# A graph network on one core: the edge list ordered by one ranking and one permutation instead of two of each

## The chip, the cores and the metric

One core of a Trainium2 chip runs the whole program in one launch. The metric is the device time of one execution in microseconds (us). The kernel before takes 5645.24 us, the median of 3 runs (5640.21 to 5648.77).

## The reference

3125 nodes with 128 features each, and 50000 edges (`src`, `dst`, a type 0 to 7). Four networks run one after the other on the same nodes, each followed by a residual sum and a layer norm:

```python
# GAT, four layers of 4 heads x 32 channels; a self-loop is added for every node
h = (x @ W).reshape(n, 4, 32)
e = leaky_relu(alpha_src[src] + alpha_dst[dst], 0.2)
alpha = softmax of e over the edges with the same dst
out = segment_sum(h[src] * alpha, dst) + bias
# relational: mean over the edges with the same src of (x @ W[type])[dst], layer norm, + x @ W_self
# mean of x[dst] over the edges with the same src, two products, row norm
# mean of x[src] over the edges with the same dst, concatenated with x, one product
```

So the edges are needed in two orders: grouped by target (with the self-loops; attention and the last layer) and grouped by source (the two in between).

## The kernel before

The 3125 nodes stand as 25 groups of 125. All later stages take edges in *chunks* of 128: edges of one target group only, so that a one-hot matrix of 128 edges by 125 places times the gathered rows adds a chunk into that group's sums in PSUM. The stage in question builds these chunk lists on the device, ahead of everything else (`order_edges`). Its input is the edge list as 125 partitions by 400 columns, "place of an edge" is `chunk` and `lane`, and a list is a tile `[lane, chunk]`.

`place` ranks edges by a digit (a stable counting sort step): block 1 makes one-hot `marks` (L227), counts them by matmuls (L250) and takes the counts by ScalarE (L259); block 2 sums the counts along the columns by a scan; block 3 spreads the starts by GpSimd and, where the digit has 125 values (`many`), by ScalarE (L369, L381), ranks by matmuls (L399, L403) and picks each edge's rank on VectorE (L332, L336); block 4 splits the position in chunk and lane.

`permute` brings values into their places without any memory scatter: for each of the columns VectorE makes two one-hot tiles times a value (`to_lane`, L473) and one one-hot over chunks (`to_chunk`, L475), and TensorE multiplies them into two PSUM tiles (L492). Beside this GpSimd scatters the list by source: for each of the 400 columns one indirect DMA (L457) writes 125 pairs of 8 bytes to the DRAM tensor `by_source`; ScalarE stages index and pairs 8 columns at a time (L438, L439).

`order_edges` calls: `place` by the source's group (400 columns, 25 digits), `target_keys`, `place` by the target's place within its group (432 columns with the self-loops, 125 digits), `permute` with the scatters of columns 0 to 207, a block that rebuilds the keys, `place` by the target's group (25 digits), `permute` with the scatters of columns 208 to 399. A last block stores `tself_list` and two rows of `sgroup`.

Then `load_attention` and `prepare_attention`, `transposed_lists` (which builds the segment masks `m_first`, `m_pen`, ... from the list), four `attention_layer`s and the other networks. In an attention layer GpSimd gathers 440 chunks (L915) while VectorE, ScalarE and TensorE work them off in blocks of 8.

The program is a row of `nc.Block()`s; within one each engine has its own queue and they meet through semaphores only. A `Fori` is a loop in hardware, a Python `for` is written out.

Of the kernel before, what the change touches and what calls it, by code (L numbers as in the profile page):

```python
# [15 lines left out]
L = 125  # L16
# [17 lines left out]
CIN = up(G + CE, BODY)  # L34
# [17 lines left out]
BESIDE = 26  # L52
# [44 lines left out]
def constants(k):  # L97

    nc = k.nc
    with nc.Block() as block:  # L100
        @block.gpsimd
        def _(pool):
# [12 lines left out]
            ch(pool, nc.gpsimd.tensor_copy(k.before16[:, :], k.before[:, :]))  # L115

# [17 lines left out]
def read_edges(k, src, dst, kind):  # L134

    nc = k.nc
    with nc.Block() as block:
# [11 lines left out]
        @block.gpsimd  # L149
        def _(pool):  # L150

            nc.gpsimd.iota(k.dst[0:LP, 0:G], [[L, G]], base=0, channel_multiplier=1,
                           allow_small_or_imprecise_dtypes=True).then_inc(k.pool_done.sem, 1)

        @block.vector
        def _(dve):
            ch = k.dve_step
            fill = slice(G + CE, CIN)
            real = slice(G, G + CE)
            dve.wait_ge(k.pool_done.sem, k.pool_done.at(1))  # L160
            dve.wait_ge(k.loaded.sem, k.loaded.at(48))
            nc.vector.memset(k.dst[0:LP, fill], 0.0)
            nc.vector.tensor_copy(k.dst[0:LP, real], k.raw[:, 1, :])
            nc.vector.tensor_copy(k.src[0:LP, real], k.raw[:, 0, :])
            ch(dve, nc.vector.tensor_copy(k.kind[0:LP, real], k.raw[:, 2, :]))

            out = slice(0, CE)
            split(k, dve, k.src[0:LP, real], k.key[0:LP, out], k.t0[0:LP, out], CE)
            ch(dve, nc.vector.memset(k.key[0:LP, CE:CMID], -1.0))
            ch(dve, nc.vector.scalar_tensor_tensor(k.t0[0:LP, out], k.kind[0:LP, real], 128.0, k.t0[0:LP, out],  # L170
                                                   ALU.mult, ALU.add))
            ch(dve, nc.vector.tensor_scalar(k.pair[:, :, 0], k.t0[0:LP, out], 1.0, None, ALU.add))
            ch(dve, nc.vector.tensor_copy(k.pair[:, :, 1], k.dst[0:LP, real]))
    k.loaded.base += 48
    k.stored.base += 64
    k.pool_done.base += 1


def target_keys(k):

    nc = k.nc
    fill = slice(G + CE, CIN)
    real = slice(G, G + CE)
    with nc.Block() as block:
        @block.vector
        def _(dve):
# [4 lines left out]
            split(k, dve, k.dst[0:LP, 0:CIN], k.t0[0:LP, 0:CIN], k.key[0:LP, 0:CIN], CIN)  # L191
            ch(dve, nc.vector.memset(k.key[0:LP, fill], -1.0))

            nc.vector.tensor_scalar(k.va[0:LP, 0:CIN], k.dst[0:LP, 0:CIN], MID, None, ALU.subtract)
            nc.vector.tensor_scalar(k.vb[0:LP, real], k.src[0:LP, real], MID, None, ALU.subtract)
            ch(dve, nc.vector.memset(k.vb[0:LP, 0:G], SELF))
            ch(dve, nc.vector.memset(k.va[0:LP, fill], 0.0))
            ch(dve, nc.vector.memset(k.vb[0:LP, fill], 0.0))


def place(k, parts, cols, digits, width, padded, chunks=0, group_row=None):
# [16 lines left out]
    many = digits > P // 2  # L218

    def marks(t, h):  # L220

        size = width * digits
        where = bass.ds((2 * t + h) * size, size) if many else slice(h * size, (h + 1) * size)
        return k.marks[0:parts, where].rearrange("p (b d) -> p b d", d=digits)
# [6 lines left out]
    with nc.Block() as block:  # L231
        @block.vector
        def _(dve):
            with dve.Fori(0, turns) as t:
                for h in range(2):
                    if not many:

                        dve.wait_ge(k.summed.sem, 2 * t + (k.summed.base + h + 1))
                    one_hots(t, h)
# [80 lines left out]
    pool_steps = 1 if many else 2  # L320
# [18 lines left out]
    with nc.Block() as block:  # L339
        @block.vector  # L340
        def _(dve):
            dve.sem_inc(k.marks_free.sem, 2)
            dve.sem_inc(k.dve_done.sem, 2)
            if many:
                with dve.Fori(0, turns) as t:
                    for h in range(2):
                        pick(dve, t, h)
            else:
                one_hots(0, 0)
                with dve.Fori(0, turns - 1) as t:  # L350
                    for h in range(2):

                        dve.wait_ge(k.marks_free.sem, 2 * t + (k.marks_free.base + h + 2))
                        one_hots(t + h, 1 - h)
                        pick(dve, t, h)
                dve.wait_ge(k.marks_free.sem, k.marks_free.at(2 * turns))
                one_hots(turns - 1, 1)
                for h in range(2):
                    pick(dve, turns - 1, h)
# [13 lines left out]
        if many:  # L373
            @block.scalar
            def _(act):
                with act.Fori(0, turns) as t:
                    for h in range(2):
                        act.wait_ge(k.pe_done.sem, 2 * t + (k.pe_done.base + h + 1))
                        act.sem_inc(k.act_turn.sem, 1)
                        for b in range(width):  # L380
                            last = nc.scalar.activation(begin[h][0][:, b, :], k.ident[:, 0:digits], ACT.Copy,  # L381
                                                        scale=tot[:, bass.ds((2 * t + h) * width + b, 1)])
                        last.then_inc(k.act_done.sem, 1)

        @block.tensor
        def _(pe):
            pe.sem_inc(k.pe_done.sem, 2)
            with pe.Fori(0, turns) as t:
                for h in range(2):
                    pe.wait_ge(k.dve_done.sem, 2 * t + (k.dve_done.base + h + 1))  # L390
                    if not many:
                        pe.wait_ge(k.marks_ready.sem, 2 * t + (k.marks_ready.base + h + 1))
                    pe.wait_ge(k.pool_done.sem, 2 * pool_steps * t + (k.pool_done.base + pool_steps * (h + 1)))
                    if many:
# [1288 lines left out]
```

## Time and profile before

| | |
|---|---|
| time, median of 3 runs | 5645.24 us |
| the profiled execution: its own time | 5660.3 us |
| its span in the trace | 5658.7 us |
| TensorE busy | 2963.5 us (52%) |
| VectorE busy | 2800.5 us (49%) |
| ScalarE busy | 471.4 us (8%) |
| GpSimd busy | 3630.1 us (64%) |
| mean granted TensorE clock | 0.671 |

The profile splits the span in 40 slices of 141 us. In the first seven and a half (the stage in question) VectorE is busy for 0.7 to 0.9 of the time; later GpSimd is the busiest engine in most slices. The profile names engines PE (TensorE matmul), PEld (its weight loads), DVE (VectorE), ACT (ScalarE), POOL (GpSimd), SP (SyncE); a q behind a name is that engine's queue.

### The profile page before, as it was taken

To read this page: it belongs to the slowest core of one execution; us is meant where nothing else is said; L and a number is where in the kernel's file an instruction comes from. 1 tells how busy PE (TensorE), PEld (TensorE's weight loads), DVE (VectorE), ACT (ScalarE), POOL (GpSimd) and SP (SyncE) were. 2 spreads that over 40 slices of the span, in tenths; PEclk is the share of its full clock that TensorE was granted. 3 is DMA by queue.
4 is the path that set the end of the run, shared out by engine and by line. 5 is a ranking of instruction groups with operands and counts; after the bars stand their busy time and mean duration, and the time that the engine had idled before them with its cause. 6 is when DMAs were issued, how large, how long until landed. Compare 5 with 4: busy or idle time off the path is not lost. (4 is left out here: it accounts for less than half of the span.)

```text
span 5658.7 us, 73214 instructions
## 1 busy us (share of the span) xinstructions
PE 2963.5 (52%) x21258; PEld 2540.8 (45%) x21266; DVE 2800.5 (49%) x4804; ACT 471.4 (8%) x1155; POOL 3630.1 (64%) x3569
## 2 busy tenths in 40 slices
PE   4656566464645464464546454256662333436664
PEld 3422222254545454464446354136662333436664
DVE  7799899678525862387328742421114111231113
ACT  1630000000210021001110021000000000100001
POOL 3477587367775777577757777037772777447772
PEclk9998778766956686667756685565555565655555
DMA  0000000052114311341125212221112111211111
GB/s 7 0 1 1 1 1 1 17 130 72 54 53 102 97 52 53 77 125 48 53 52 139 60 53 52 52 86 53 53 53 31 53 53 53 31 41 53 53 53 28
DMA packets 159477, 289.91 MB, mean 51 GB/s; under 512 B 64474, under 2 KB 90168, under 8 KB 159058
## 3 DMA queue, kind: packets, MB, share of 16 engines
q0 software_dynamic: 109824, 199.76, 16.9%
q1 hardware_dynamic: 49484, 87.80, 4.4%
q8 instruction: 117, 1.92, 0.1%
q14 instruction: 52, 0.43, 0.0%
HBM read 261.84 MB, written 25.06 MB: 51 GB/s over the span
## 5 line engine op out<-in xcount | busy, mean ns | idle before, releaser
L915 POOL DMA_INDIRECT held<-table,tsrc x1760 | 1746.9, 993 | 698.8 <-issue 534.4
L970 PE MATMUL ps<-rows_of,member 128*125 128x128 f32 x2544 | 854.2, 468 | 675.0 <-DMA rows_of<-table,sdst 332.6
L970 PEld LDWEIGHTS ps<-rows_of,member 128*125 128x125 f32 x2544 | 638.9, 328 | 700.2 <-issue 700.2
L970 PE MATMUL ps<-held,member 128*125 128x128 f32 x3520 | 599.7, 339 | 655.3 <-DVE held L948 490.8
L970 PEld LDWEIGHTS ps<-held,member 128*125 128x125 f32 x3520 | 549.0, 245 | 676.8 <-issue 676.8
L915 POOL DMA_INDIRECT rows_of<-table_rel,skind x416 | 393.3, 945 | 345.8 <-ACTq L1010 219.3
L1254 PE MATMUL ps<-scores_src,y 125*128 125x100 bf16 x5376 | 445.7, 251 | 276.5 <-DVE y L1199 276.5
L942 DVE TENSOR_TENSOR member<-sloc,ps 128x1000 f32<-128x1000 f16 (+1 forms) x108 | 124.8, 1157 | 924.5 <-PE ps L973 463.1
L915 POOL DMA_INDIRECT rows_of<-table,tsrc x440 | 416.0, 945 | 254.6 <-issue 133.8
L948 DVE TENSOR_TENSOR held<-held,ps 128x1024 f32<-128x1024 f32 (+2 forms) x228 | 268.8, 1179 | 626.2 <-DMA held<-table,tsrc 626.2
L457 POOL DMA_INDIRECT by_source<-at_pair,at_row x400 | 475.6, 1189 | 139.9 <-issue 121.2
L915 POOL DMA_INDIRECT rows_of<-table,sdst x416 | 393.3, 945 | 216.9 <-issue 126.5
L1254 PEld LDWEIGHTS ps<-scores_src,y 125*128 125x128 bf16 x5376 | 401.2, 120 | 291.0 <-issue 216.8
L492 PE MATMUL ps<-to_chunk,to_lane 125*128 125x416 f16 (+1 forms) x1696 | 397.3, 397 | 242.3 <-DVE to_chunk L475 242.3
L973 PEld LDWEIGHTS ps<-one,member 128*125 128x125 f32 x1712 | 468.3, 334 | 0.0
L492 PEld LDWEIGHTS ps<-to_chunk,to_lane 125*128 125x128 f16 (+1 forms) x1696 | 177.7, 110 | 462.3 <-DVE to_chunk L475 289.0
L473 DVE TENSOR_SCALAR to_lane<-count,lane,va 125x128 f16<-125x128 f16 (+1 forms) x848 | 367.4, 433 | 2.2 <-DVEq L465 1.9
L973 PE MATMUL ps<-one,member 128*125 128x1 f32 x1712 | 361.4, 280 | 0.0
L473 DVE TENSOR_SCALAR to_lane<-count,lane,vb 125x128 f16<-125x128 f16 (+1 forms) x848 | 357.7, 422 | 0.0
L942 DVE TENSOR_TENSOR member<-tloc,ps 128x1000 f32<-128x1000 f16 (+2 forms) x228 | 263.7, 1157 | 186.2 <-PE ps L979 185.8
L1256 PE MATMUL ps<-scores_own,y 125*128 x1792 | 351.4, 199 | 0.0
L990 ACT CAST member<-member 128x1000 bf16<-128x1000 f32 (+2 forms) x228 | 227.1, 996 | 1160.4 <-DVE member L942 1160.4
(300 smaller groups left out, 3779.9 us busy)
## 6 DMA issues: line engine op xcount, KB each, us to landing
h<-place_list SPq DMA_DIRECT2D x112, 500.0 KB
held<-table,tsrc POOLq DMA_INDIRECT x1760, 2.5
table_rel<-stage SPq DMA_DIRECT2D x50, 250.0 KB
rows_of<-table,tsrc POOLq DMA_INDIRECT x440, 2.5
rows_of<-table_rel,skind POOLq DMA_INDIRECT x416, 2.5
rows_of<-table,sdst POOLq DMA_INDIRECT x416, 2.5
by_source<-at_pair,at_row POOLq DMA_INDIRECT x400, 2.6
table<-h SPq DMA_DIRECT2D x32, 187.5 KB
```

The lines of the kernel that those rows point to most:

```text
L457: nc.gpsimd.indirect_dma_start(k.by_source, bass.IndirectOffsetOnAxis(ap=k.at_row[h][:, b:b + 1], axis=0), k.at_pair[h][:, b, :], None).th ...
L473: nc.vector.tensor_scalar(k.to_lane[h][0:parts, b, n, :], k.count16[0:parts, 0:P], lane, v[0:parts, bass.ds(i, 1)], ALU.is_equal, ALU.mult)
L492: last = nc.tensor.matmul(k.ps[:, 512 * n:512 * n + chunks], k.to_lane[h][0:parts, b, n, :], k.to_chunk[h][0:parts, b, 0:chunks], start=Fa ...
L915: nc.gpsimd.indirect_dma_start(rows[n % slots][:, b * D:(b + 1) * D], None, table, bass.IndirectOffsetOnAxis(ap=index[:, i + b:i + b + 1], ...
L942: nc.vector.tensor_tensor(k.member[n % 2][:, 0:size, :], col(label[:, i], L), row(digits, size), ALU.is_equal).then_inc(k.marks_ready.sem, 1)
L948: nc.vector.tensor_tensor(x, x, col(k.ps[:, at:at + size * HEADS], C), ALU.mult).then_inc(k.weighed.sem, 1)
L970: last = nc.tensor.matmul(k.ps[0:L, bass.ds(to_acc[b], D)], one, rows[n % slots][:, b * D:(b + 1) * D], start=False, stop=False, skip_grou ...
L973: last = nc.tensor.matmul(k.ps[0:L, bass.ds(to_sum[b], 1)], one, k.one32[:, 0:1], start=False, stop=False, skip_group_check=True)
L990: nc.scalar.copy(k.member16[n % 2][:, 0:size, :], k.member[n % 2][:, 0:size, :]).then_inc(k.halved.sem, 1)
L1254: nc.tensor.matmul(k.ps[:, to:to + G * HEADS], hot, k.scores_src[:, n, :], start=(n == 0), stop=(n == 2))
L1256: last = nc.tensor.matmul(k.ps[:, to + G * HEADS:to + G * HEADS + 3 * HEADS], hot, k.scores_own[:, bass.ds(at[b], 3 * HEADS)], start=True, ...
```

## The change

The ranking by the target's place, the first `permute`, the key-rebuilding block, the third `place` and the second `permute` go. In their stead:

- `rank_in_columns`: for every column of 125 edges, TensorE compares all pairs of its edges: each edge becomes a vector of 128 numbers (one-hot of its place, and three numbers in which two groups agree only if they are the same), and the products of these vectors, with a penalty below the diagonal and a bias, leave 1 for "same target and earlier in the column". Their sums are the rank within the column. The same tiles give `met`, how many edges each target has in each column. Four columns make one quad; 100 quads, written out, two in flight.
- `segment_starts`: from `met` the start of every target's segment and, by 25 scans of 400, where it stands at every column (`begins`).
- `rank_all`: looks these starts up for every edge by matmuls and adds the rank.
- `permute`: one permutation, with one value (the source) and one mark at the first edge of each target. Self-loops are put in as these first edges.
- `transposed_lists` fills the marks forward along the list to get the places.
- The scatters by source: 198 beside `rank_in_columns`, 198 in `permute`, straight from `row_of` and `pair`, and one at the end of each attention layer's gathers.
- `group_points`, 29 GpSimd instructions, beside the first block of the one `place` that is left.

```diff
-BESIDE = 26
+QUAD = 4
+QUADS = CE // QUAD
+EARLY = 396
+LATER = (CE - EARLY) // 4
+END = float(L + 1)
@@ constants
+            ch(pool, nc.gpsimd.tensor_copy(k.ident16[:, :], k.ident[:, :]))
+            ch(pool, nc.gpsimd.affine_select(out=k.late16[:, :], in_=k.zeros[:, 0:P], compare_op=ALU.is_gt,
+                                             fill=-3.0, base=0, pattern=[[1, P]], channel_multiplier=-1))
+            ch(pool, nc.gpsimd.memset(k.minus[:, :], -14.0))
+            ch(pool, nc.gpsimd.iota(k.lane_of[:, :], [[0, 1]], base=0, channel_multiplier=1,
...
@@ read_edges
+            split(k, dve, k.dst[:, :], k.dst_group[:, :], k.dst_place[:, :], CE)
+            ch(dve, nc.vector.tensor_scalar(k.va[:, :], k.src[:, :], MID, None, ALU.subtract))
...
+def scatter(k, pool, rows, pairs, first, last):
+    for c in range(first, last):
+        k.nc.gpsimd.indirect_dma_start(
+            k.by_source, bass.IndirectOffsetOnAxis(ap=rows[:, c:c + 1], axis=0), pairs[:, c, :],
+            None).then_inc(k.scattered.sem, 16)
@@ rank_in_columns
+        def _(pool):
+            scatter(k, pool, k.row_of, k.pair, 0, EARLY // 2)
+        def _(dve):
+            def mark(t):
+                c = slice(QUAD * t, QUAD * (t + 1))
+                if t >= 2:
+                    dve.wait_ge(k.turned.sem, k.turned.at(t - 1))
+                nc.vector.tensor_copy(k.at_place[t % 2][:, :, L:], k.point[:, c, :])
+                nc.vector.tensor_tensor(k.at_place[t % 2][:, :, 0:L], col(k.dst_place[:, c], L),
+                                        row(k.count16[0:LP, 0:L], QUAD), ALU.is_equal)
+                nc.vector.tensor_tensor(k.in_group[t % 2][:, :, :], col(k.dst_group[:, c], G),
+                                        row(k.count16[0:LP, 0:G], QUAD), ALU.is_equal).then_inc(k.marks_ready.sem, 1)
+            def take(t):
+                dve.wait_ge(k.turned.sem, k.turned.at(t + 1))
+                nc.vector.tensor_copy(k.met[:, :, QUAD * t:QUAD * (t + 1)],
+                                      counted(t).rearrange("l (c g) -> l g c", g=G)).then_inc(k.taken.sem, 1)
...
+            def lift(t):
+                act.wait_ge(k.turned.sem, k.turned.at(t + 1))
+                nc.scalar.copy(flat(k.place_rows[:, QUAD * t:QUAD * (t + 1), :]), turned(t)).then_inc(k.lifted.sem, 1)
+            def sift(t):
...
+                nc.scalar.activation(k.earlier[t % 2][:, :], matched(t), ACT.Relu,
+                                     bias=k.minus[0:LP, :]).then_inc(k.sifted.sem, 1)
+            for t in range(QUADS):
+                if t + 1 < QUADS:
+                    lift(t + 1)
+                sift(t)
...
+            def turn(t):
...
+                for j in range(QUAD):
+                    nc.tensor.matmul(turned(t)[:, LP * j:LP * (j + 1)], k.at_place[t % 2][:, j, :],
+                                     k.ident16[0:LP, 0:LP], start=True, stop=True)
+                    last = nc.tensor.matmul(counted(t)[:, G * j:G * (j + 1)], k.at_place[t % 2][:, j, 0:L],
+                                            k.in_group[t % 2][:, j, :], start=True, stop=True)
+            def match(t):
...
+                nc.tensor.matmul(matched(t), k.ident16[0:LP, 0:LP], row(k.late16[0:LP, 0:LP], QUAD), start=True,
+                for j in range(QUAD):
...
+                    last = nc.tensor.matmul(to, edge, edge, start=False, stop=False, skip_group_check=True)
+            def add(t):
...
+                    last = nc.tensor.matmul(k.ps[0:LP, c:c + 1], k.earlier[t % 2][:, LP * j:LP * (j + 1)],
+                                            k.ones16[0:LP, 0:1], start=True, stop=True)
+            turn(0)
+            for t in range(QUADS):
+                if t + 1 < QUADS:
+                    turn(t + 1)
+                match(t)
+                if t:
+                    add(t - 1)
@@ segment_starts
+            ch(dve, nc.vector.tensor_reduce(k.many[:, :], k.met[:, :, :], AX.X, ALU.add))
...
+            for g in range(G):
+                at = k.running[g % 2]
+                ch(dve, nc.vector.tensor_copy(at[:, 0:1], k.many[:, g:g + 1]))
+                ch(dve, nc.vector.tensor_tensor_scan(at[:, 1:CE + 1], k.ones[0:L, 0:CE], k.met[:, g, :],
+                                                     k.many[:, g:g + 1], ALU.mult, ALU.add))
+                lane, whole = k.begins[:, :, G + g], k.begins[:, :, g]
+                ch(dve, nc.vector.tensor_scalar(k.rounded[:, :], at[:, 0:CE], 1.0 / P, -HALF, ALU.mult, ALU.add))
+                ch(dve, nc.vector.tensor_scalar(k.rounded[:, :], k.rounded[:, :], ROUND, -ROUND, ALU.add, ALU.add))
+                nc.vector.tensor_scalar(whole, k.rounded[:, :], float(P), None, ALU.mult)
+                ch(dve, nc.vector.scalar_tensor_tensor(lane, k.rounded[:, :], -float(P), at[:, 0:CE], ALU.mult, ALU.add))
@@ rank_all (50 turns of 8 columns)
+                nc.vector.tensor_tensor(k.picks[t % 2][:, :, :], col(k.dst_group[:, c], G), row(k.count16[0:LP, 0:G], B),
+                                        ALU.is_equal).then_inc(k.look_step.sem, 1)
...
+                                        ALU.mult).then_inc(k.seen.sem, 1)
...
+                nc.vector.tensor_reduce(k.pos[0:LP, c], picked.rearrange("p (b x) -> p b x", b=B), AX.X,
+                                        ALU.add).then_inc(k.look_step.sem, 1)
@@ permute
+            scatter(k, pool, k.row_of, k.pair, EARLY // 2, EARLY)
+            pool.wait_ge(k.scattered.sem, k.scattered.at(16 * EARLY))
...
+            for t in range(turns):
...
+                for b in range(B):
+                    c = slice(B * t + b, B * t + b + 1)
+                    lanes(k.to_lane[t % 2][0:LP, b, :], LP, k.lane[0:LP, c], k.va[:, c])
+                    last = chunks(k.to_chunk[t % 2][0:LP, b, :], LP, k.chunk[0:LP, c])
+                last.then_inc(k.marks_ready.sem, 1)
+            for g in range(G):
...
@@ order_edges
-    place(k, LP, CIN, L, 8, False)
-    permute(k, LP, CIN, CMID, k.va[:, 0:CMID], k.vb[:, 0:CMID], 0, BESIDE)
...
-    place(k, P, CMID, G, 26, True, KD, k.tgroup)
-    permute(k, P, CMID, KD, k.tself[:, :], k.t0[:, 0:KD], BESIDE, CE // B)
+    place(k, LP, CMID, G, 26, True, KS, k.sgroup, lambda pool: group_points(k, pool))
+    target_rows(k)
...
+    rank_in_columns(k)
+    segment_starts(k)
+    rank_all(k)
+    permute(k)
@@ transposed_lists
+            ch(dve, nc.vector.tensor_tensor_scan(k.filled[:, :], k.held_on[:, :], marked, 0.0, ALU.mult, ALU.add))
...
+            ch(dve, nc.vector.tensor_tensor_scan(k.begun[:, :], one, k.begun[:, :], 0.0, ALU.mult, ALU.max))
...
@@ attention_layer
             sweep_gpsimd(k, pool, k.held, k.table, k.tsrc, blocks)
+            scatter(k, pool, k.late_row, k.late_pair, LATER * i, LATER * (i + 1))
+            if i == 3:
+                pool.wait_ge(k.scattered.sem, k.scattered.at(16 * CE))
```

## Rows read from the trace of the kernel before

**Rows 1.** Busy time by stretch: start:end, length, each engine's busy us (instructions), PEclk, DMA share, GB/s.
```profile
17.42:105.36 87.94, 43.72 (x516) 30.54 (x516) 67.50 (x87) 12.21 (x24) 49.42 (x32) 1.00 0.00 0
105.36:109.78 4.42, 0.00 (x0) 0.00 (x0) 3.21 (x12) 0.00 (x0) 0.00 (x0) 1.00 0.00 0
109.78:1075.43 965.65, 591.92 (x2974) 303.29 (x2974) 901.04 (x2830) 153.42 (x602) 626.30 (x487) 0.86 0.05 1
334.17:663.27 329.10, 192.68 (x866) 89.54 (x866) 323.01 (x1298) 7.83 (x52) 247.45 (x209) 0.89 0.08 1
754.84:1075.43 320.59, 206.37 (x834) 88.40 (x834) 313.87 (x1258) 7.34 (x48) 228.21 (x192) 0.85 0.07 1
1075.43:1094.99 19.56, 2.96 (x12) 2.50 (x12) 3.66 (x16) 0.00 (x0) 0.91 (x3) 0.50 0.14 29
1094.99:1112.10 17.11, 3.94 (x17) 2.89 (x17) 12.04 (x26) 0.00 (x0) 0.38 (x2) 0.60 0.02 7
```

**Rows 2.** Timeline, TensorE behind a loading block: start, us, instruction [idle before, releaser].
```profile
1087.66 1.09 PE L652 MATMUL ps<-ident,w_gat 128*128 128x128 f32 x4 [18.67 <-PEq L593]
```

**Rows 3.** All scatters of the line: duration ns min/median/max; time to landing.
```profile
L457 POOL DMA_INDIRECT by_source<-at_pair,at_row x400: 1183/1190/1414, 335.5 to 1041.3; - x134
...
DMA to landing us min/median/max: 2.5/2.6/2.9
```

**Rows 4.** Timeline of the first permute, GpSimd and VectorE together.
```profile
641.54 0.30 DVE L473 TENSOR_SCALAR to_lane<-count,lane,va 125x128 f16<-125x128 f16 x1
...
641.83 1.19 POOL L457 DMA_INDIRECT by_source<-at_pair,at_row  x1 [0.30 <-issue]
...
643.03 0.29 DVE L473 TENSOR_SCALAR to_lane<-count,lane,va 125x128 f16<-125x128 f16 x1
...
643.32 1.19 POOL L457 DMA_INDIRECT by_source<-at_pair,at_row  x1 [0.30 <-issue]
```

**Rows 5.** Timeline of the second permute after its last scatter, VectorE.
```profile
1042.96 0.32 DVE L475 TENSOR_SCALAR to_chunk<-count,chunk 128x448 f16<-128x448 f16 x1
1043.21 0.30 DVE L473 TENSOR_SCALAR to_lane<-count,lane,va 128x128 f16<-128x128 f16 x1
1043.43 0.30 DVE L473 TENSOR_SCALAR to_lane<-count,lane,vb 128x128 f16<-128x128 f16 x1
```

**Rows 6.** VectorE by form, 0 to 1112 us: count | busy us, mean ns | idle before.
```profile
L336 DVE TENSOR_REDUCE pos<-picked 125x1000 f32 x54 | 64.5, 1195 | 7.6
...
L332 DVE TENSOR_TENSOR picked<-ps,marks 125x650 f32<-125x650 f32 x16 | 13.2, 824 | 3.7 <-PE ps L403 3.7
...
L270 DVE TENSOR_TENSOR_SCAN t<-ones,tot 25x416 f32<-25x416 f32 x2 | 2.0, 1012 | 0.1
...
L286 DVE TENSOR_SCALAR tot<-basis 128x416 f32<-128x416 f32 x2 | 0.8, 378 | 0.1
...
L422 DVE SCALAR_TENSOR_TENSOR lane<-chunk,pos 125x416 f32<-125x416 f32 x1 | 0.6, 592 | 0.0
```

**Rows 7.** GpSimd by form, 0 to 1112 us.
```profile
L369 POOL TENSOR_TENSOR begin<-basis,ident 128x650 f16<-128x650 f32 x32 | 42.9, 1341 | 0.0
```

**Rows 8.** Timeline of TensorE in an attention layer's lookup, two of its steps.
```profile
1201.82 0.41 PE L1254 MATMUL ps<-scores_src,y 125*128 125x100 bf16 x3
...
1202.09 0.41 PE L1254 MATMUL ps<-scores_src,y 125*128 125x100 bf16 x3
```

**Rows 9.** Timeline of TensorE in the counting block of the second ranking.
```profile
142.68 2.41 PE L250 MATMUL ps<-ones,marks 125*125 125x1 f16 x16 [0.46 <-ACT tot L259]
```

**Rows 10.** ScalarE by form, 0 to 3700 us.
```profile
L1095 ACT ACTIVATE member<-ps,b_col 128x375 f32<-128x375 f32 x24 | 13.8, 573 | 44.9 <-PE ps L1146 44.7
```

**Rows 11.** All gathers of the line from 1150 to 1720 us: duration ns min/median/max.
```profile
L915 POOL DMA_INDIRECT held<-table,tsrc x438: 941/947/2682, 1152.7 to 1719.7; - x146
```

**Rows 12.** Timeline of the first attention layer's end.
```profile
1722.18 0.94 POOL L915 DMA_INDIRECT held<-table,tsrc  x1 [0.30 <-issue]
...
1729.99 0.42 DVE L948 TENSOR_TENSOR held<-held,ps 128x256 f32<-128x256 f32 x1 [2.25 <-DMA held<-table,tsrc]
```

More of the change, by code:

```diff
@@ L235, in _ @@
                 for h in range(2):
-                    if not many:
-                        dve.wait_ge(k.summed.sem, 2 * t + (k.summed.base + h + 1))
+                    dve.wait_ge(k.summed.sem, 2 * t + (k.summed.base + h + 1))
                     one_hots(t, h)
+        @block.gpsimd
+        def _(pool):
+            beside(pool)
         @block.tensor
@@ L371, in _ @@
                                                     k.pool_done.sem, 1)
[L373 to L383, printed above, removed]
         @block.tensor
@@ L503, in order_edges, with group_points, scale, join @@
-def order_edges(k):
-    nc = k.nc
-    place(k, LP, CMID, G, 26, True, KS, k.sgroup)
-    target_keys(k)
-    place(k, LP, CIN, L, 8, False)
-    permute(k, LP, CIN, CMID, k.va[:, 0:CMID], k.vb[:, 0:CMID], 0, BESIDE)
+def group_points(k, pool):
+    nc, ch = k.nc, k.pool_step
+    g = k.dst_group[:, :]
+    a, b, c, r, x, y, z = (k.scratch[:, n, :] for n in range(7))
+    def scale(out, ins, mul, add):
+        ch(pool, nc.gpsimd.tensor_scalar(out, ins, mul, add, ALU.mult, ALU.add))
+    def join(out, one, other, op):
+        ch(pool, nc.gpsimd.tensor_tensor(out, one, other, op))
+    for at, to in ((8.0, a), (16.0, b), (24.0, c)):
+        ch(pool, nc.gpsimd.tensor_scalar(to, g, at, None, ALU.is_ge))
+    join(r, a, b, ALU.add)
+    scale(x, r, 1.0, 1.0)
+    join(x, x, c, ALU.subtract)
+    join(r, r, c, ALU.add)
+    scale(r, r, -8.0, 0.0)
+    join(r, r, g, ALU.add)
+    scale(y, b, -2.0, 2.0)
+    join(y, y, a, ALU.add)
+    scale(z, a, -2.0, 3.0)
+    join(z, z, b, ALU.add)
+    join(z, z, c, ALU.add)
+    for at, to in ((4.0, x), (2.0, y)):
+        ch(pool, nc.gpsimd.tensor_scalar(a, r, at, None, ALU.is_ge))
+        scale(b, a, -at, 0.0)
+        join(r, r, b, ALU.add)
+        scale(a, a, -2.0, 1.0)
+        join(to, to, a, ALU.mult)
+    scale(r, r, -2.0, 1.0)
+    join(z, z, r, ALU.mult)
+    for n, what in enumerate((x, y, z)):
+        ch(pool, nc.gpsimd.tensor_copy(k.point[:, :, n], what))
@@ L544, in order_edges, with segment_starts @@
+    k.marks_ready.base += QUADS
+    k.turned.base += QUADS
+    k.taken.base += QUADS
+    k.lifted.base += QUADS
+    k.matched.base += QUADS
+    k.sifted.base += QUADS
+    k.summed.base += QUADS
+def segment_starts(k):
+    nc = k.nc
+    size_row, size_col = k.ps[0:L, 0:G], k.ps[0:G, 512:513]
+    earlier, before = k.ps[0:L, 1024:1024 + G], k.ps[0:G, 1536:1537]
+    chunks = k.ps[0:1, 2048:2048 + KD]
     with nc.Block() as block:
@@ new lines, in _ @@
+            ch(dve, nc.vector.tensor_tensor_scan(k.first_of[:, :], k.ones[0:L, 0:G], k.room[:, :], 0.0, ALU.mult, ALU.add))
+            ch(dve, nc.vector.tensor_tensor(k.first_of[:, :], k.first_of[:, :], k.room[:, :], ALU.subtract))
+            ch(dve, nc.vector.tensor_tensor(k.first_of[:, :], k.first_of[:, :], earlier, ALU.add))
+            ch(dve, nc.vector.tensor_scalar(k.many[:, :], k.first_of[:, :], 1.0, None, ALU.add))
+            size, room, end = (k.small[0:G, n:n + 1] for n in range(3))
@@ L1534, in gnn_kernel @@
         k.summed = signal("summed")
[L1535 removed]
+        k.scattered, k.matched, k.sifted = signal("scattered"), signal("matched"), signal("sifted")
         k.gathered = [signal(f"gathered{h}") for h in range(HELD)]
@@ L1558, in gnn_kernel @@
+            k.lane_of = sb("lane_of", [P, 1], F32, sorting)
+            k.sgroup = sb("sgroup", [P, KS], I32, sorting)
             constants(k)
[L1559 to L1562 removed]
```

472 lines of the change are left out of this document (294 added, 178 removed).

## The prediction

> **What bounds the kernel now.** I read the busy time by stretch first, cut where the blocks change hands. The edge ordering ends at 1075 us. Of it 965.65 us, from the ranking by the target's place to the last list operations, are what the change replaces, and VectorE is busy for 901.04 of them; the two permutes alone are 329.10 and 320.59 us with VectorE busy for 323.01 and 313.87 [rows 1]. So VectorE bounds the replaced part. All of it is on the path of the end: blocks run one after the other over all engines, as one sees where TensorE, which waits for no signal of the loads, stands idle for 18.67 us until the loading block of another engine is over [rows 2]. A microsecond saved here is one saved at the end, and a block is as long as its slowest engine, GpSimd included.
>
> Second, the scatters. Each of the 400 takes 1.19 us, with hardly any spread (1183 to 1414 ns, median 1190) [rows 3], and the next starts 1.49 us after it: 0.30 us of issue lie between [rows 4]. 400 x 1.49 = 596 us of GpSimd queue, which lie under the two permutes today. VectorE does six instructions in the same 1.49 us [rows 4]; without scatters a column of three takes 0.69 us (0.25 for the chunk one-hot, 0.22 for each lane one-hot) [rows 5], so a scatter costs VectorE some 0.12 us.
>
> The consequence decides the case: the change takes VectorE's work away, but 396 of the scatters stay in two blocks. GpSimd becomes the bound of both.
>
> **The change part by part.**
> *Removed:* 965.65 us [rows 1].
>
> *`rank_in_columns`*, by GpSimd: 198 x 1.49 = 295 us, with the start 295.7. It holds as long as a quad (100 of them) takes less than 2.95 us on the others. VectorE: four numbers follow from the forms in rows 6: a two-input or reducing instruction costs about 0.13 us and 1.06 ns for each element ((1195 - 824)/350). The quad's 500-wide one-hot is 0.66, the 100-wide one 0.24, the copy from PSUM 0.24, the 12-wide copy 0.14: 1.3 us. ScalarE: an activation from PSUM of 375 columns takes 573 ns [rows 10], so 500 columns are at most 0.76, two of them 1.5 us. TensorE: 16 small products and one of 500 columns. The lookup's four products of the same kind repeat every 0.27 us, 0.07 each [rows 8]; the counting block's took 2.41/16 = 0.15 each [rows 9]. That bounds the 16 by 1.1 and 2.4 us; with five of the 100-column products for the long one (0.35) TensorE needs 1.5 to 2.8 us. I take 1.9, nearest to the lookup, whose instructions are written out or address directly as here. All three lie under 2.95, so GpSimd's 295.7 stands: 0 to +85 us around it if TensorE's upper end meets further stalls, -48 if the scatter's period falls to that of a gather (below).
>
> *`segment_starts`:* 25 times a scan of 400 (1012 ns x 400/416 = 0.97 us), three scalar operations at 0.378 and one three-operand at 0.57 [rows 6], a one-column copy (0.14) and five chain gaps of about 0.03: 2.96 us, together 74. The sum over 10,000 elements of `met` is 10.7 us by the slope above; some twenty one-column steps and three hand-offs to TensorE come to 7, the five chunk rows to 3, the block's change of hands to 0.6. Sum 96 us. Nothing hides it, GpSimd is idle here. Bounds: 75 if the unchained operation overlaps more, 115 if the strided result costs as much as the three-operand form.
>
> *`rank_all`:* 50 turns of 200, 400 and 400 elements (0.35 + 0.56 + 0.56 us by the same slope) and two waits of its own engine at 0.05 to 0.14 us: 1.62 us, so 81, and 4 for the end: 85 us (80 to 95). TensorE's eight products, 0.6 to 1.2 us, lie beside.
>
> *`permute`:* VectorE has 400 x (0.25 + 0.22) = 188 us, 198 x 0.12 = 24 for the scatters beside it, 76 one-hots of nodes and ends at 0.23 = 17 and 5 for the list: 234 us. GpSimd has 198 x 1.49 = 295, then the landing of the last, 2.6 us [rows 3]: 298 us with the change of hands. GpSimd sets the end again, with 60 us to spare.
>
> *Small parts.* The constants and `read_edges` gain some ten instructions of 0.13 to 0.59 us: +2.8. `group_points` puts 29 GpSimd instructions of 400 elements into the first block of the ranking by source (87.94 us as a whole [rows 1]). By GpSimd's 1341 ns for 650 elements [rows 7] they are at most 29 x 0.83 = 24 us; the 16 one-hots of 650 in that block (0.82 each) cover 13 at least. Bounds 0 and +24; I take +8, as both engines work there and the block waits for both. `target_rows` drops 8 of the 12 instructions of its 4.42 us [rows 1]: -2. The store of `sgroup`, a part of the 19.56 us after the ordering [rows 1], moves ahead of the ranking: 0. `transposed_lists` (17.11 us, VectorE busy 12.04 with 26 instructions [rows 1]) gets two scans of 512 (1.25 each), one three-operand and one reduce of 512 (0.7 each), and some 15 others; four instructions and four transposes go. I take +8 (5 to 15), and -0.5 for a load that goes. Its new store has 5 us of VectorE work after it and is hidden.
>
> *The four late scatters:* GpSimd's last gather of a layer starts at 1722.18, and the layer's last blocks still work at 1729.99 [rows 12]; one scatter of 1.49 us and in the fourth layer its landing of 2.6 us end by 1728. Nothing, or +1.5 each without that cover.
>
> **Sum:** -965.65 + 295.7 + 96 + 85 + 298 + 2.8 + 8 - 2 + 7.5 = -175 us. The profiled execution took 5660.3 us and would take 5485; it lies 15 us above the median of the runs, so I put the same difference on the median: 5645 - 175 = 5470 us.
>
> **The rivals.**
> *The scatter gets faster.* A gather on the same queue takes 0.947 us [rows 11], and a period of 1.25 with the same issue. If the scatter's other 0.24 us are waits that VectorE's scalar operations cause (all 400 ran beside them), then `rank_in_columns`, where VectorE does mostly two-input operations, runs at 198 x 1.25 = 248 us (-48), and in `permute` the 47 scatters after VectorE's end run faster (-11): 5412 us. For it: the gap to the gather. Against it: the spread of 1183 to 1190 is that of a fixed cost, though the two engines met in many phases. The Trainium skill speaks for this rival ("SBUF — State Buffer", section "Who interferes with whom"): VectorE and GpSimd share a port pair as an exclusive lock, scalar operations in a two-port mode contend and the second to issue blocks fully, while a two-input operation is said not to have stalled descriptor writing. By that rule the sum would be this rival's 5412; the trace shows the meeting only from VectorE's side, as the 0.12 us per scatter.
>
> *The quads are slower than the scatters.* TensorE's upper 2.8 us, with one hand-off of 0.46 [rows 9] left uncovered on each quad and a share of others, make about 3.5 us a quad: 350 us instead of 296, 5524 us. For it: the clock granted in the replaced stretch is 0.86 on average [rows 1], and TensorE has more to do here than there. Against it: two quads are in flight and every queue is ordered for that.
>
> *Slower than before: the two-deep pipeline runs as one lap.* Each quad goes TensorE, ScalarE, TensorE, ScalarE, TensorE. If the two buffers and the fixed order of the queues let one quad through at a time, a lap is 8 x 0.15 + 0.6 + 1.0 + 0.7 + 0.6 us of work and four hand-offs of 0.46 [rows 9], about 5.9 us: 590 us for the block, +294, 5764 us. It turns the gain into a loss from 4.70 us a quad (2.95 + 175/100). For it: five hand-offs in a row are more than in any block of the trace. Against it: `add` comes one quad late and `turn` one early, which is what opens the lap.
>
> *It doesn't do what it says*, in that the shorter ordering is no shorter because the scatters fill it, is part of the forecast: they take 591 us of it, and the forecast is what is left.
>
> **How the numbers follow.** The forecast (5470, give or take 20) gets 0.55, the faster scatter 0.20, the slower quads 0.14, the single lap 0.06, and 0.05 go to what I haven't seen. The range for 8 in 10 runs from the faster scatter to the slower quads, with the bounds of `segment_starts` and of `group_points` around them: 5405 to 5540. A measurement of this kernel tells about 0.2%, 11 us, from no change. Faster: 0.55 + 0.20 + 0.14 + a part of the unseen, 0.92; within 0.2%: 0.02; slower: 0.06.
>
> **What would show it.** In the profile after: two stretches of about 295 us in which GpSimd is busy for 0.8 and its scatters follow every 1.49 us, VectorE being idle at the end of both; between them some 180 us without GpSimd; the first gather of the first attention layer about 175 us earlier; the four layers unchanged in length. A scatter of 0.95 us shows the first rival, scatters that end well before their block the second and third; `segment_starts` of 150 us would show that I mis-sized VectorE's scans. The prediction is wrong if the ordering's blocks are bound by another engine than GpSimd, or if the layers change by more than 10 us.

## The result, and the profile after

The changed kernel took 5571.37 us (median of 4 runs, 5568.57 to 5575.2) against 5645.62 us before on the same chip (median of 4 runs, one more than in the table above): a ratio of 0.987, interval 0.9853 to 0.9887. Forecast were 5470 us, range 5405 to 5540. The sign and the mechanism came as forecast, the size did not: 74 us were won of 175. Between the two profiled executions 87 us were won, 5660.3 to 5573.2; 13 us of the distance to the forecast are only that the profiled execution of before lay 15 us above its median and that of after 2 us above its own.

Busy time by stretch after, one row for each block of the ordering; the columns are those of [rows 1].

```profile
20.09:121.91 101.82, 44.59 (x516) 31.20 (x516) 72.94 (x88) 12.31 (x24) 81.01 (x61) 1.00 0.00 0
125.63:438.59 312.96, 107.13 (x1700) 98.81 (x1700) 104.71 (x401) 105.17 (x200) 239.97 (x198) 0.68 0.08 2
438.59:585.03 146.44, 3.23 (x11) 1.42 (x11) 137.41 (x176) 0.00 (x0) 0.00 (x0) 0.50 0.00 0
585.03:664.83 79.80, 52.20 (x401) 46.34 (x402) 74.59 (x165) 0.00 (x0) 0.00 (x0) 0.50 0.00 1
664.83:985.35 320.52, 131.22 (x453) 45.01 (x453) 234.38 (x884) 0.00 (x0) 247.42 (x198) 0.71 0.08 2
```

They are `place`, `rank_in_columns`, `segment_starts`, `rank_all` and `permute`. In the second and the fifth GpSimd is busy for 240 and 247 us and no other engine for more than 107 and 234: it bounds them, as forecast. In the third VectorE is busy for 137 of 146 us, and this is the surprise: 96 were forecast. The first layer's first product shows the sum, in TensorE's timeline before (first line) and after (second): it starts 82.2 us earlier.

```profile
1131.36 1.48 PE L1146 MATMUL ps<-ident,y 125*128 125x125 f32 x6 [24.20 <-PEq L593]
1049.13 1.27 PE L1403 MATMUL ps<-ident,y 125*128 125x125 f32 x5 [27.00 <-PEq L805]
```

Where VectorE's time in `segment_starts` goes is seen in its groups by line (count | busy us, mean ns | idle before). Lines 592 and 593 are the same kind of operation on 400 numbers; the first writes them side by side, the second into `begins`, where neighbours lie 50 half-precision numbers, 100 bytes, apart. Line 594 writes the same way.

```profile
L592 DVE TENSOR_SCALAR chunk<-chunk 125x400 f32<-125x400 f32 x25 | 9.2, 369 | 0.9
L593 DVE TENSOR_SCALAR begins<-chunk 125x400 f16<-125x400 f32 x25 | 27.4, 1097 | 0.9
L594 DVE SCALAR_TENSOR_TENSOR begins<-chunk,picked 125x400 f16<-125x400 f32 x25 | 55.6, 2224 | 0.0
```

The third finding is in GpSimd's timeline (start, us, instruction, idle time before). Each block has five places like the first two rows, after 39 scatters each: 2.39 us of issue instead of 0.30. The rows at 700 and 760 us show two paces of the scatter beside VectorE's one-hots.

```profile
186.11 1.18 POOL L196 DMA_INDIRECT by_source<-pair,row_of  x1 [0.31 <-issue]
189.68 1.33 POOL L196 DMA_INDIRECT by_source<-pair,row_of  x1 [2.39 <-issue]
...
699.84 1.19 POOL L196 DMA_INDIRECT by_source<-pair,row_of  x1 [0.30 <-issue]
701.33 1.19 POOL L196 DMA_INDIRECT by_source<-pair,row_of  x1 [0.30 <-issue]
...
759.95 1.33 POOL L196 DMA_INDIRECT by_source<-pair,row_of  x1 [0.30 <-issue]
761.59 1.32 POOL L196 DMA_INDIRECT by_source<-pair,row_of  x1 [0.31 <-issue]
```

### The profile page after: what moved, and what is told of

It reads as the page before. It is cut to its first block and busy times, and to the rows that moved or that the text cites. A ratio compares the mean times of both kernels' runs of the same rounds, so it can differ in the third digit from the quotient of the medians.

```text
span 5571.4 us, 65061 instructions
## 1 busy us (share of the span) xinstructions
PE 2667.8 (48%) x20860; PEld 2426.9 (44%) x20861; DVE 2464.5 (44%) x3609; ACT 423.6 (8%) x753; POOL 3524.3 (63%) x3514
## 5 line engine op out<-in xcount | busy, mean ns | idle before, releaser
L196 POOL DMA_INDIRECT by_source<-pair,row_of x396 | 487.4, 1231 | 380.8 <-ACTq L699 228.8
L1195 DVE TENSOR_TENSOR member<-tself_last,ps 128x1000 f32<-128x1000 f16 (+2 forms) x57 | 66.0, 1160 | 488.1 <-PE ps L1226 488.0
L1513 PEld LDWEIGHTS ps<-scores_own,y 125*128 125x128 bf16 x1792 | 231.5, 129 | 0.1
L1470 DVE TENSOR_TENSOR share<-ps,member 128x1600 f32<-128x1600 f32 x112 | 204.4, 1825 | 11.9
L1478 DVE TENSOR_REDUCE score<-share 128x1600 f32 (+1 forms) x112 | 202.6, 1809 | 0.0
```

The costliest lines, as they stand in the source:

```text
L196: k.nc.gpsimd.indirect_dma_start(k.by_source, bass.IndirectOffsetOnAxis(ap=rows[:, c:c + 1], axis=0), pairs[:, c, :], None).then_inc(k.sca ...
L1195: nc.vector.tensor_tensor(k.member[n % 2][:, 0:size, :], col(label[:, i], L), row(digits, size), ALU.is_equal).then_inc(k.marks_ready.sem, 1)
L1470: nc.vector.tensor_tensor(k.candidates.rearrange("p b (e g) -> p b e g", e=HEADS), got[:, :, 0:G * HEADS].rearrange("p b (e g) -> p b e g" ...
L1478: nc.vector.tensor_reduce(k.score_src[:, chunks, :], k.candidates.rearrange("p b (e g) -> p b e g", e=HEADS), AX.X, ALU.add).then_inc(k.lo ...
L1513: last = nc.tensor.matmul(k.ps[:, to + G * HEADS:to + G * HEADS + 3 * HEADS], hot, k.scores_own[:, bass.ds(at[b], 3 * HEADS)], start=True, ...
```

## The experiments

Ratios are to the kernel before, on the same chip; that of the changed kernel is 0.987.

**The table of starts turned round.**

```diff
-            k.begins = everything[0:L, :].rearrange("p (c x) -> p c x", c=CE)
+            k.begins = everything[0:L, :].rearrange("p (x c) -> p c x", c=CE)
```

> The table of segment starts is laid out by group, then column, instead of by column, then group: VectorE's two writes of 400 half-precision numbers per group become contiguous, TensorE's reads of 50 numbers in the ranking become strided (800 bytes apart). Nothing else changes. Theory (the stride of the writes makes the 50 us by which segment_starts exceeds the forecast): the whole-number write falls from 1.10 to 0.37 us and the lane write from 2.22 to 0.59 us, segment_starts from 146 to about 98 us, the kernel by 48 us to about 5523 us. Rival (the block is long because its scans and chain gaps were sized too low, the layout doesn't matter): the two writes and the block stay, 5571 us. Second rival (the stride only moves the cost): TensorE's eight products per turn get longer than VectorE's 1.6 us a turn in rank_all, which grows from 80 by up to the 48 us won.

5522.32 us, ratio 0.9772 (0.9753 to 0.979). The blocks `segment_starts` and `rank_all` by stretch:

```profile
441.56:536.55 94.99, 3.23 (x10) 1.42 (x11) 85.98 (x175) 0.00 (x0) 0.00 (x0) 0.50 0.00 0
536.55:616.32 79.77, 53.54 (x401) 46.30 (x402) 74.54 (x164) 0.00 (x0) 0.00 (x0) 0.50 0.00 1
```

The groups by line, VectorE's two writes and TensorE's products, which now read with the stride:

```profile
L649 PE MATMUL ps<-begins,place_rows 125*125 125x50 f16 x400 | 53.5, 292 | 22.0 <-DVE picked L663 19.2 <-PEq L558 2.9
...
L594 DVE SCALAR_TENSOR_TENSOR begins<-chunk,picked 125x400 f16<-125x400 f32 x25 | 14.2, 568 | 0.0
...
L593 DVE TENSOR_SCALAR begins<-chunk 125x400 f16<-125x400 f32 x25 | 9.2, 370 | 0.9
```

2224 ns become 568 and 1097 become 370; the block is 51.4 us shorter and takes 95.0 us, where the prediction's sum, which has no stride in it, had 96. TensorE's product took 285 ns before and 292 now, and `rank_all` is the same: the stride costs the writer, not this reader. Both rivals fall. The Trainium skill has the rule that I missed ("SBUF — State Buffer", section "Door 1: The DMA port swizzle"): accesses that stay in one 16-byte line run at full pace, each step to a new line pays. VectorE's writes agree with it, at 3.0 and 3.9 times the time (why two factors, no run shows); TensorE's reads of 50 numbers, 800 bytes apart, don't show it.

**The early scatters left out.** The 396 scatters of `rank_in_columns` and `permute` go, with the wait for them:

```diff
-            scatter(k, pool, k.row_of, k.pair, 0, EARLY // 2)
...
-            scatter(k, pool, k.row_of, k.pair, EARLY // 2, EARLY)
-            pool.wait_ge(k.scattered.sem, k.scattered.at(16 * EARLY))
```

> The 396 scatters of the two blocks are left out (the list by source stays empty but for the four late columns), nothing else changes. Theory (GpSimd's queue sets the end of both blocks): rank_in_columns falls from 312 to about 107 us, the time of the 100 quads on ScalarE at 1.05 us each, and permute from 320 to about 213 us (VectorE's 237 less 198 x 0.12 for the meeting with the scatters): -205 and -107, the kernel at about 5260 us. If VectorE's 237 us in permute don't depend on the scatters: permute 237, 5284 us. Rival (the quads are slow by themselves and the scatters only fill the time): rank_in_columns stays above 250 us and the kernel above 5400.

The blocks by stretch, `rank_in_columns` and `permute`:

```profile
125.73:234.51 108.78, 106.82 (x1700) 98.58 (x1700) 104.76 (x401) 105.20 (x200) 0.00 (x0) 1.00 0.01 3
460.65:674.39 213.74, 117.01 (x453) 41.92 (x453) 209.96 (x884) 0.00 (x0) 0.00 (x0) 0.87 0.00 0
```

312.96 us become 108.8 and 320.5 become 213.7, as expected, and the layers start 311 us earlier: GpSimd bounds both blocks, as its 198 scatters at 1.49 us [rows 3, 4] had said, and the rival of slow quads falls (1.09 us each, not 1.9 or 3.5). Yet the whole took 5582.8 us. The expectation had not thought of the two networks by source: the list that is left is filled with zeros, so that nearly every gather there fetches one and the same row. The DMA engines are then busy for 0.99 of the time in both sweeps of gathers, instead of 0.21, and the gathers land late (DMA issues, median us to landing; 2.5 with the real list):

```profile
rows_of<-table_rel,skind POOLq DMA_INDIRECT x416, 79.6
rows_of<-table,sdst POOLq DMA_INDIRECT x416, 82.5
```

From first to last gather these two sweeps took 618 and 615 us instead of 518 each, 1.49 us a gather instead of 1.25, and after each the next stage began 62 and 55 us later. So this run's total says nothing of the scatters, its blocks do.

**Waits, and a loop.** In the first block written out, two signals and waits; in the second a loop:

```diff
+            for n in range(0, EARLY // 2, B):
+                landed = k.halves[n // B % 2]
+                if n >= 2 * B:
+                    pool.wait_ge(landed.sem, landed.at(16 * B * (n // (2 * B))))
+                scatter(k, pool, k.row_of, k.pair, n, min(n + B, EARLY // 2), landed)
...
+            with pool.Fori(0, rounds) as t:
+                for h in range(2):
+                    pool.wait_ge(k.index_ready.sem, 4 * t + (k.index_ready.base + 2 * h + 2))
```

> Two forms of issuing the same scatters, against the five stalls of 2.05 us in each block, one after every 40 scatters. In rank_in_columns they stay written out, but every group of eight waits until the group two before it has landed (at most 16 in flight). In permute 192 of the 198 are issued by a hardware loop of two groups of eight from two small buffers that ScalarE fills, as in the kernel before, and six written out. Theory 1 (the stalls come from the written-out instructions, whatever is in flight): five stalls stay in the first block, none are in the second, -10 us, about 5561. Theory 2 (too many transfers in flight): no stall in either, -20 us, about 5551. Theory 3 (a property of the queue after 40 transfers): both blocks keep five stalls, 5571. The waits themselves cost under 0.1 us a group, under 3 us a block.

5566.52 us, ratio 0.9846 (0.983 to 0.9863). No stall in either block, which spoke for the second theory; but `permute` got no shorter:

```profile
126.05:432.83 306.78, 111.94 (x1700) 102.91 (x1700) 104.94 (x400) 106.47 (x200) 240.90 (x198) 0.69 0.08 2
658.84:978.97 320.13, 133.90 (x453) 45.48 (x453) 241.25 (x884) 7.22 (x48) 253.81 (x198) 0.71 0.08 2
```

There the scatters beside VectorE's one-hots followed at 1.63 us, from the first on, 132 of them, where the changed kernel has 85 at this pace and the others at 1.49. Of the ten microseconds that the stalls had cost, 6.6 went into this slower pace, and 3 into the end of the block: the DRAIN, the instruction with which an engine closes a block, took GpSimd 3.2 us instead of 0.3. A scatter lands 2.6 us after its issue, so no more than two are in flight and "too many in flight" can't be the cause; the waits had changed the signals too.

**Points alone, signals in turn, and a wait that waits for nothing.**

```diff
+            for n in range(0, EARLY // 2, B):
+                scatter(k, pool, k.row_of, k.pair, n, min(n + B, EARLY // 2), k.halves[n // B % 2])
...
+            for n in range(EARLY // 2, EARLY, 2 * B):
+                pool.wait_ge(k.seen.sem, k.seen.at(0))
+                scatter(k, pool, k.row_of, k.pair, n, min(n + 2 * B, EARLY))
```

> Three independent edits, each read in its own block. (1) The 29 GpSimd instructions of group_points move out of the ranking by source into a block of their own behind it. If they are what lengthened that ranking from 87.9 to 101.8 us, it falls back to 88 and their own block takes 20 to 27 us; if the ranking is long for another reason (the new place of its tiles), it stays near 100. (2) In rank_in_columns the 198 scatters count on two signals in turn, eight on each, with no wait before the end. (3) In permute the first of every sixteen scatters waits for a signal that has long been given, so the wait costs nothing and says nothing of the transfers. Theory A (a stall comes after some 39 scatters that run on with no wait at all): five stalls of 2 us in the first block, none in the second. Theory B (one signal that counts too many transfers): none in the first block, five in the second. Theory C (the queue must see that its transfers have landed): five in both.

5575.96 us, one run. `place`, `group_points` alone, `rank_in_columns` and `permute`:

```profile
20.26:108.22 87.96, 43.69 (x516) 30.52 (x516) 66.48 (x87) 12.21 (x24) 49.42 (x32) 1.00 0.00 0
108.22:136.67 28.45, 0.00 (x0) 0.00 (x0) 0.00 (x0) 0.00 (x0) 25.63 (x29) 1.00 0.00 0
140.39:445.97 305.58, 106.88 (x1700) 98.64 (x1700) 104.62 (x401) 105.08 (x200) 239.68 (x198) 0.68 0.08 2
671.98:987.21 315.23, 130.82 (x453) 44.91 (x453) 228.59 (x884) 0.00 (x0) 242.17 (x198) 0.71 0.08 2
```

`place` is back at its 87.9 us: the points alone had lengthened it by 13.9, half of their own 28. And theory B holds: two signals without any wait, no stall; one signal with a wait before the first of every sixteen scatters, five stalls, as here in the second block:

```profile
729.37 1.20 POOL L196 DMA_INDIRECT by_source<-pair,row_of  x1 [0.30 <-issue]
732.97 1.19 POOL L196 DMA_INDIRECT by_source<-pair,row_of  x1 [2.41 <-issue]
```

**Runs of signals.** Turns of 36 on two signals in the first block; in the second every 33rd scatter on another signal:

```diff
+            for n in range(EARLY // 2, EARLY, 33):
+                scatter(k, pool, k.row_of, k.pair, n, n + 32)
+                scatter(k, pool, k.row_of, k.pair, n + 32, n + 33, k.halves[0])
```

> Against the stalls alone. In rank_in_columns two signals take turns after every 36 scatters (runs under 39, no wait). In permute every 33rd scatter counts on another signal, the others on one; no wait. Theory A (the stall comes in a run of 39 scatters on one signal, and any scatter on another one ends the run): no stall in either block. Theory B (a signal must rest for longer than one scatter, long enough that its transfers have landed): none in the first block, about four or five in the second. Theory C (each signal stalls after its own 39 scatters, rest or not): two on each signal in the first block, four or five in the second. The total says little: 5560 to 5575 us.

5551.44 us, one run, no stall in either block. Theory A: a stall comes after 39 scatters in a row on one signal, and one scatter on another signal ends the row. The blocks by stretch:

```profile
125.95:430.55 304.60, 106.86 (x1700) 98.62 (x1700) 104.62 (x400) 105.08 (x200) 240.28 (x198) 0.68 0.08 2
656.63:956.94 300.31, 127.38 (x453) 44.01 (x453) 222.54 (x884) 0.00 (x0) 234.97 (x198) 0.72 0.08 2
```

`permute` is 300.3 us, where the prediction had 298: all its scatters kept the fast pace of 1.49 us. 2.7 us of it are GpSimd's closing DRAIN, which took 0.3 in the changed kernel. The first block ends with a wait for the landing here, which the changed kernel hasn't there.

**The scatters spread.** With the turned table, the 400 scatters go where GpSimd is idle, for example

```diff
+CUTS = (0, 70, 132, 183, 331)
+LATE_LOADS, LATE_TABLE, LATE_START, LATE_END = 6, 11, 12, 1
...
+            scatter(k, pool, k.row_of, k.pair, CUTS[1], CUTS[2])
```

> The contiguous writes of the first of these experiments, and the 400 scatters dealt out over blocks where GpSimd is idle: 70 in rank_in_columns, 62 in segment_starts, 51 in rank_all, 148 in permute, 6 while the attention's weights load, 11 while its input loads, 12 at the start and one at the end of each attention layer. Theory (GpSimd's queue bounds two blocks and nothing waits for the scatters before the second network): rank_in_columns about 112 us, segment_starts 100, rank_all 85, permute 242, the rest as in the changed kernel: 5571 - 200 - 46 + 5 - 78 = about 5250 us. Rival (a scatter beside VectorE's work costs VectorE what GpSimd saves, more than the 0.12 us each): segment_starts and rank_all grow by tens of us, about 5300. Second rival (the 12 scatters at a layer's start delay its first gather): each layer up to 18 us longer, about 5320.

5277.59 us, ratio 0.9338 (0.9322 to 0.9354), against 5250 expected. `segment_starts` and `rank_all`, with 62 and 51 scatters beside them:

```profile
240.83:347.75 106.92, 3.24 (x11) 1.43 (x11) 95.95 (x176) 0.00 (x0) 82.83 (x62) 0.50 0.07 2
347.75:428.80 81.05, 53.53 (x401) 46.29 (x402) 75.13 (x164) 0.00 (x0) 60.85 (x51) 0.50 0.08 2
```

VectorE's busy time grew by 10 us in the first and by 0.6 in the second, where nearly all its operations have two inputs or reduce. In the first nearly all of the growth is in two scalar operations, 369 and 370 ns without scatters beside them; the scans (1052 without) and the three-operand form (568) kept their time:

```profile
L593 DVE TENSOR_TENSOR_SCAN picked<-ones,many,met 125x400 f32<-125x400 f32 x25 | 26.3, 1053 | 0.9
L597 DVE TENSOR_SCALAR chunk<-chunk 125x400 f32<-125x400 f32 x25 | 14.5, 581 | 0.9
L599 DVE SCALAR_TENSOR_TENSOR begins<-chunk,picked 125x400 f16<-125x400 f32 x25 | 14.1, 563 | 0.0
L598 DVE TENSOR_SCALAR begins<-chunk 125x400 f16<-125x400 f32 x25 | 13.1, 526 | 0.9
```

The layers lost time as well: GpSimd's timeline at the end of the first layer shows twelve scatters from 1348.91 on, over 7.69 us before the table is there, and the first gather still came 38.6 us after the scatter at the old layer's end. It was 34.5 in the changed kernel (1640.22 to 1674.71), and up to 36.6 between its later layers.

```profile
1335.61 1.22 POOL L197 DMA_INDIRECT by_source<-late_pair,late_row  x1 [0.30 <-issue]
1348.91 1.20 POOL L197 DMA_INDIRECT by_source<-late_pair,late_row  x1 [12.07 <-POOLq L1332]
...
1374.20 0.98 POOL L1182 DMA_INDIRECT held<-table,tsrc  x1 [7.69 <-DMA table<-h]
```

**Dealt out again.** `LATE_START, LATE_END = 4, 7`, and 15 in `transposed_lists`.

> The spread scatters dealt out again, to the same theory: 67 in rank_in_columns, 63 in segment_starts, 50 in rank_all, 144 in permute, 6 and 11 beside the two loads, 15 in transposed_lists, and of eleven in each attention layer four at the start and seven after the last gather. If the 12 at a layer's start were what made the way from one layer's last gather to the next one's first 4 us longer (their packets lie before the table's stores), 4 of them cost about 1.4 us a layer: -11 us; the gaps of 6 us that the last scatters left at the end of rank_in_columns and of permute go: -9; 15 scatters beside VectorE in transposed_lists cost about 3: in all -17, about 5260 us against the 5278 of the first spread. Rival (the scatters after a layer's last gather delay its tail instead): 5270 to 5285.

5278.19 us, ratio 0.9332 (0.9319 to 0.9345): nothing won. The layers began 7.5 us earlier, and lost it at their ends, as the rival had it:

```profile
1324.15 1.22 POOL L197 DMA_INDIRECT by_source<-late_pair,late_row  x1 [0.30 <-issue]
1333.14 1.19 POOL L197 DMA_INDIRECT by_source<-late_pair,late_row  x1 [0.30 <-issue]
1343.16 1.19 POOL L197 DMA_INDIRECT by_source<-late_pair,late_row  x1 [8.83 <-POOLq L1333]
1365.74 0.97 POOL L1183 DMA_INDIRECT held<-table,tsrc  x1 [16.92 <-DMA table<-h]
```

The next block began 8.83 us after the seventh scatter, though TensorE had ended with it. It waited for GpSimd's closing DRAIN (duration in ns min/median/max, first and last start):

```profile
L1333 POOLq DRAIN  x4: 7802/24513/24526, 1317.6 to 3175.1; - x4
```

In the first layer it ends at 1342.15, and in each of the first three it ends 7.8 us after the last scatter. What it does in this time stays open.

**The spread with two signals.** `LATE_START, LATE_END = 8, 1`, the early scatters on two signals in turns of eight.

> The spread once more, with what the two before it showed: eight scatters at the start and one at the end of each attention layer, 69, 63, 51 and 148 in the four ordering blocks, 7, 15 and 11 beside the loads and the lists, and the early ones count on two signals in turns of eight. Theory: no stall of 2 us is left in the ordering; the way from one layer's last gather to the next one's first returns from 43 us (seven scatters behind the gathers) to about 36, which is 4 x 6 us; the rest stays: about 5255 us. Rival (the 7 us don't hang on the scatters behind the gathers but on something else in the layer's end): 5275 to 5280 again.

5259.56 us, ratio 0.9303 (0.929 to 0.9315): the best version, 6.97% under the kernel before. No stall is left, and the four blocks by stretch are

```profile
126.00:239.96 113.96, 111.95 (x1700) 102.92 (x1700) 104.99 (x401) 106.48 (x200) 87.75 (x69) 1.00 0.08 4
239.96:346.18 106.22, 3.23 (x10) 1.42 (x11) 95.05 (x175) 0.00 (x0) 83.73 (x63) 0.51 0.07 2
346.18:426.39 80.21, 53.53 (x401) 46.29 (x402) 74.98 (x165) 0.00 (x0) 60.48 (x51) 0.50 0.08 2
426.39:650.94 224.55, 127.09 (x453) 43.91 (x453) 222.29 (x884) 0.00 (x0) 175.59 (x148) 0.80 0.08 2
```

525 us instead of 860. The quads bound the first and VectorE the other three, busy for 75 to 222 us; GpSimd's last scatter ends 0.2 to 4.3 us before their work does; only in the second block its closing DRAIN comes last, 2.4 us behind VectorE. From one layer's last gather to the next one's first 38.6 to 40.0 us pass (36 expected, 35.7 to 37.8 in the changed kernel), so eight scatters at a layer's start seem to cost some 3. From the fourth layer's last gather to the next network's first it took 227.8 us instead of 220.3, which no run explains.

## Why the prediction was wrong

The mechanism was right: VectorE's work left the path, GpSimd became the bound of two blocks, 396 scatters filled them. Leaving them out, spreading them out and the busy rows show it. What failed are sizes of terms, nearly all on one side:

- *`segment_starts`, +50 us (96 forecast, 146 measured), the step that failed most.* The prediction took each of the 25 x 2 writes into `begins` at the time of its form with neighbouring outputs, and let its bound of 115 us cover "the strided result". I sized the operations by count and form and not by where the output lies; the turned table proved it, with 51.4 us. The scans, which I had named as the suspect, took 1.05 us against 0.97. With this term right the time would have lain in the range: the run with the turned table took 5522.32 us, still 52 above the forecast.
- *`permute`, +22 us (298 forecast, 320.5 measured).* Five stalls of 2.1 us, and some 85 scatters at 1.63 us. The run without stalls at the fast pace took 300.3. That VectorE's busy time came out as forecast (234) is luck: the 24 us for the meeting with the scatters were reckoned at the pace of 1.49, and at that pace alone VectorE was busy for 222.5 us, 12.6 more than without scatters. The trace of before could not show the stalls: its scatters ran in eights on two signals, each 1.49 us after the last [rows 4].
- *`rank_in_columns`, +17 us (295.7 forecast, 313.0 measured).* Five stalls, 10 us, and about 70 scatters beside the quads at 1.56 us, 5 us. The remaining 2 are the block's ends. That the quads were to take 1.9 us each was wrong too, 1.09 are measured, and without consequence.
- *`place`, +6 us (8 forecast, 13.9 measured).* The points' 29 instructions were taken as covered to two thirds, and half was covered.
- *`rank_all`, -5 us (85 forecast, 79.8 measured); `target_rows` +1; the constants and the lists within 0.5.* These held.

Together some +93 on -175, which gives the -82 us at the layers' start. The layers and networks were 5 us shorter than before. The seven sweeps of gathers add up to 4.7 of them, in the networks by gathers of 943 ns instead of 945; the run with the turned table, where these stages are the same, has 946, so this differs between executions and is not the change's doing. The late scatters cost nothing, as forecast.

*The rivals.* The faster scatter is refuted: with VectorE, TensorE and ScalarE idle (after 240 us) the scatter took 1.19 us. The rule of the Trainium skill that spoke for it ("SBUF — State Buffer", "Who interferes with whom") is about the port that VectorE and GpSimd share, and the 0.24 us over a gather are not that. The meeting costs some 0.07 us a scatter beside the quads, and between nothing and 0.14 beside the one-hots. Slower quads and the single lap are refuted by the 108.8 us without scatters.

The range failed with the largest term. Each term had its bounds, but the only allowance for the strided write, the bound of 115 us, was 31 us short, and none allowed for a stall or a slower scatter beside the same one-hots.

## What to carry to other kernels

Before a VectorE instruction gets its price from one of the same form, look at its output's layout: a table written once per column and read once per row should be laid out for the writer, where the reader (here TensorE) doesn't mind. When work leaves a bounding engine, ask what fills the blocks now, and whether it needs to be in those blocks at all: here spreading it won more than three times what the change itself had won. And read an experiment that leaves out data by its blocks: what the missing data feed can become slow by itself.

## What the runs showed of the hardware

- A strided half-precision write by VectorE, 100 bytes apart, takes 1.10 instead of 0.37 us for 400 numbers, and 2.22 instead of 0.57.
- GpSimd's scatters stall for 2.1 us after 39 in a row that count on one signal; a wait that is already satisfied doesn't help, a scatter on another signal does. A new block starts the count again. Why 39 stays open.
- Scatters and VectorE's one-hots lock into step, six instructions to a scatter, at 1.49 us (699.84 to 701.33) or at 1.63 (759.95 to 761.59). What picks the pace stays open: one block changed it after stalls, the loop had the slow one from the start.
- Scatters lengthen two of VectorE's scalar operations on 400 numbers, from 369 to 581 ns and from 370 to 526, and leave its scans (1052 and 1053) and three-operand operations (568 and 563) as they were.
- Gathers from a list of zeros, 128 times the same row, follow every 1.49 us instead of 1.25 with the DMA engines busy for 0.99 of the time, and land after 80 us instead of 2.5.
- A few scatters behind a layer's last gather hold up its end, by 5.7 us for seven: GpSimd's closing DRAIN ended 7.8 us after the last of them.
